# Routing tokens batch by batch inside the second attention of a transformer block on one Trainium2 core

## The chip, the cores and the metric

One core of a Trainium2 chip runs the whole program. The metric is device time in microseconds (us). The kernel before ran three times: 1836.88, 1831.79 and 1833.53 us, median 1833.53 us.

## The reference

The input x has 4 batches of 1024 tokens of 256 numbers. What is computed:

```
mod = silu(c) @ wmod                      # shifts, scales, gates; gates kept off zero
h   = layernorm(x)*(1+ca) + sa
x   = x + ga * attention1(h)              # causal, 16 heads, low-rank q and k/v, rotary positions
h   = layernorm(x)*(1+cb) + sb
Q,K,V of h                                # 16 heads, 8 numbers a head, not causal
ao  = softmax(Q K / sqrt(8)) V            # 128 numbers a token
mla = [ao, 0] @ o_w + o_b
probs = softmax(mla @ router_w + router_b)          # 8 experts
two largest per token, their weights normalised to sum 1
moe = sum over the 2 experts of weight * (gelu(mla @ w1[e] + b1[e]) @ w2[e] + b2[e])
out = x + gb * (h + 0.3 * moe)
```

An expert's first layer can be taken straight from `ao`: `mla @ w1[e] = ao @ (o_w[:128] @ w1[e]) + o_b @ w1[e]`. The kernel computes those folded weights on the chip.

## The kernel before, in words

The program is a row of stages, each of which writes its results to DRAM and the next reads them: `from_x` (first norm, q/k/v), `attention` a1, `between` (output projection, second norm, q/k/v), `attention` a2, `route`, `experts`. Each engine runs the stages' code in this order, by an order written out by hand; waits are on semaphores. SyncE (SP) issues nearly all DMAs, in order, and blocks at a wait.

**a2**, the second attention, works in 16 units (4 batches times 4 groups of 4 heads), u = 0 to 15. A unit has L = 16 steps (2 halves of 512 queries times 8 blocks of 128 keys). In a step TensorE computes four score tiles (L1012), ScalarE takes their exponential (L877), TensorE multiplies with V (L1055). The exponent needs the row maximum first, and that is found by computing all scores once more: 32 "looks" per unit. In a look TensorE makes a pair of 128x512 tiles (L976) in one of two bank pairs of PSUM and VectorE reduces them to maxima (L908). The looks of unit u+2 are spread over the steps of units u and u+1, two a step; those of unit 0 stand in a prologue ahead of the first step, and eight more items behind them (seven looks of unit 1 and the turn of unit 0). Once per unit, in step 12, comes a "turn": VectorE closes the maxima (L915), TensorE transposes them into a bank pair of the looks (L991), VectorE splits them in two bf16 rows (L923, L925), and SP copies these into Q (L812). The order on TensorE around a turn: look, scores of the next step, turn, more scores (L1012), V product, then the next look.

**route** starts when a2 is over. For 8 tiles of 512 tokens: SP loads the attention output and its reciprocal denominators (L1561, L1562), VectorE multiplies them (L1663), TensorE computes router logits (L1778) and transposes the tile to token rows (L1783), ScalarE copies the rows (L1643). Then VectorE runs one chain of small dependent instructions over all 32 token blocks at once, 128x256 elements each (L1681 to L1757): softmax, the two largest, their shares, a count per expert, and each token's slot in one list in which the experts' tokens lie behind each other, rounded up to 512. TensorE counts with two matmuls (L1803, L1804). GpSimd (POOL) then scatters the token rows to their slots in the DRAM buffer `xs` with 64 indirect DMAs (L1634). Beside this, `fold` computes the folded first-layer weights of the 8 experts: SP loads w1, TensorE multiplies it with o_w (L1792, L1795), ScalarE rounds (L1651), VectorE takes the rest (L1762, L1765), SP stores both.

**experts** runs 23 tiles of 512 rows: SP loads an expert's weights (L1890 to L1893, the expert's number read from SBUF) and a tile of rows from `xs` (L1900, a fixed address). The rows of the first tile wait for all 64 scatters (`sent`). `xs` is filled with blank rows by one DMA that ScalarE issues when `from_x` is over (L1485), 6.07 MB.

## Time and profile before

| what | us |
|---|---|
| median of three runs | 1833.53 |
| time of the profiled execution | 1836.5 |
| its span | 1834.7 |
| prologue of a2, first maxima | 750.6 to 786.9 |
| a2, last V product ends | about 1439 |
| first scatter of `route` | 1482.15 |
| first TensorE instruction of `experts` | 1567.18 |

In the span TensorE is busy 85%, VectorE 76%, ScalarE 62%, GpSimd 15%. Times in rows are us from the start of the span. The engine names are PE (TensorE matmul), PEld (its weight load), DVE (VectorE), ACT (ScalarE), POOL (GpSimd), SPq (SyncE issuing a DMA). The granted clock of TensorE is 1.00 at 2.4 GHz and 0.50 at 1.2 GHz.

### The profile page before, as it was taken

To read this page: it belongs to the slowest core of one execution; us is meant where nothing else is said; L and a number is where in the kernel's file an instruction comes from. 1 tells how busy PE (TensorE), PEld (TensorE's weight loads), DVE (VectorE), ACT (ScalarE), POOL (GpSimd) and SP (SyncE) were. 2 spreads that over 40 slices of the span, in tenths; PEclk is the share of its full clock that TensorE was granted. 3 is DMA by queue.
4 is the path that set the end of the run, shared out by engine and by line. 5 is a ranking of instruction groups with operands and counts; after the bars stand their busy time and mean duration, and the time that the engine had idled before them with its cause. 6 is when DMAs were issued, how large, how long until landed. Compare 5 with 4: busy or idle time off the path is not lost.

```text
span 1834.7 us, 32941 instructions
## 1 busy us (share of the span) xinstructions
PE 1564.3 (85%) x12240; PEld 711.5 (39%) x12240; DVE 1387.9 (76%) x2292; ACT 1146.4 (62%) x1730; POOL 266.3 (15%) x291
## 2 busy tenths in 40 slices
PE   6878999999999799589999999999998760799991
PEld 2333445454454477212222222222221410688880
DVE  5888888888887177899999999999993140455556
ACT  2552666666667444158888888888888400687880
POOL 2342310000000121000000000000000057244441
PEclk8885999999999899679999999999999786899995
DMA  3449652322321566311111111111101247377767
GB/s 116 124 122 302 194 131 53 77 65 60 76 51 23 154 208 192 105 42 28 30 30 41 37 28 28 31 30 30 29 8 56 76 165 291 126 250 243 248 216 289
DMA packets 195853, 202.04 MB, mean 110 GB/s; under 512 B 93730, under 2 KB 154168, under 8 KB 191732
## 3 DMA queue, kind: packets, MB, share of 16 engines
q1 hardware_dynamic: 174956, 164.74, 31.2%
q0 software_dynamic: 8768, 28.98, 4.3%
q10 hardware_dynamic: 11976, 6.26, 1.4%
q8 instruction: 98, 1.61, 0.4%
q14 instruction: 55, 0.45, 0.1%
HBM read 124.99 MB, written 74.39 MB: 109 GB/s over the span
## 4 chain that ended last, share of the span: by engine, by line
PE 24%; DVE 21%; issue 4%; POOL 3%; DMA 3%; ACT 2%; SPq 1%; ACTq 0%; POOLq 0%; DVEq 0%
DVE a_peak L908 19%; PE bank L1055 7%; PE bank L1012 5%; PE bank L2062 4%; POOL xs L1634 3%; PE bank L976 2%; DMA p_b<-b 2%; PE bank L2063 2%; ACT a_prob L877 1%; PE bank L2048 1%; PE bank L2049 1%; PE bank L2050 1%; ACT a_out L867 1%; DVE p_pair L2025 1%; DVE p_pair L2027 1%
## 5 line engine op out<-in xcount | busy, mean ns | idle before, releaser
L877 ACT ACTIVATE a_prob<-bank 128x512 f32<-128x512 f32 (+3 forms) x1152 | 822.4, 764 | 327.5 <-PE bank L1012 176.7
L908 DVE TENSOR_REDUCE a_peak<-bank 128x2 f32<-128x1024 f32 x512 | 600.8, 1218 | 26.5 <-PE bank L976 17.3
L1012 PE MATMUL bank<-a_Q,a_K 50*128 50x512 bf16 (+7 forms) x2560 | 493.9, 349 | 31.3 <-ACT a_prob L877 15.8
L976 PE MATMUL bank<-a_K,a_Q 48*128 48x512 bf16 (+3 forms) x1792 | 470.9, 377 | 51.0 <-DVE a_peak L908 27.7
L1055 PE MATMUL bank<-a_prob,a_V 128*9 128x512 f32 (+4 forms) x3584 | 431.1, 553 | 5.3 <-ACT a_out L867 3.8
L910 DVE TENSOR_REDUCE a_peak<-bank 128x1 f32<-128x512 f32 (+3 forms) x768 | 376.8, 550 | 65.4 <-PE bank L983 44.2
L1012 PEld LDWEIGHTS bank<-a_Q,a_K 50*128 50x128 bf16 (+1 forms) x2560 | 152.7, 94 | 391.6 <-ACT a_prob L877 310.5
L976 PEld LDWEIGHTS bank<-a_K,a_Q 48*128 48x128 bf16 x1792 | 112.6, 94 | 277.4 <-DVE a_peak L910 125.1
L2062 PE MATMUL bank<-p_weights,p_hidden 128*128 128x512 f32 x368 | 133.7, 396 | 0.1
L1926 POOL DMA_INDIRECT ys<-p_y,p_to x92 | 96.3, 1047 | 136.7 <-DVE p_y L2005 122.3
L983 PE MATMUL bank<-ident,mask_qk 64*128 64x64 bf16 x1024 | 107.1, 194 | 0.0
L2063 PE MATMUL bank<-p_weights,p_hidden 128*128 128x256 f32 x368 | 103.8, 282 | 0.0
L1997 DVE TENSOR_TENSOR p_hidden<-p_g,p_hidden 128x512 fp32r<-128x512 f32 x92 | 63.4, 689 | 48.3 <-ACT p_hidden L1945 48.1
L983 PEld LDWEIGHTS bank<-ident,mask_qk 64*128 64x128 bf16 x1024 | 88.6, 99 | 28.7 <-issue 4.6
L1610 POOL MEMSET p_rank<- 128x1 f32 x8 | 0.3, 92 | 678.4 <-DMA p_rden<-rden 678.4
L1055 PEld LDWEIGHTS bank<-a_prob,a_V 128*9 128x9 f32 (+1 forms) x3584 | 56.9, 91 | 77.0 <-issue 65.6
L1941 ACT ACTIVATE p_g<-bank,p_b 128x512 f32<-128x512 f32 x92 | 63.3, 688 | 24.3 <-PE bank L2050 21.0
L2062 PEld LDWEIGHTS bank<-p_weights,p_hidden 128*128 128x128 f32 x368 | 69.5, 189 | 16.6 <-ACT p_g L1941 0.6
L1020 PE MATMUL bank<-ident,mask_kq 64*128 64x64 bf16 x1024 | 75.6, 189 | 0.0
L1634 POOL DMA_INDIRECT xs<-p_row,p_slot x64 | 61.4, 960 | 89.0 <-issue 89.0
L1020 PEld LDWEIGHTS bank<-ident,mask_kq 64*128 64x128 bf16 x1024 | 66.2, 95 | 19.2 <-issue 1.0
L2063 PEld LDWEIGHTS bank<-p_weights,p_hidden 128*128 128x128 f32 x368 | 69.7, 189 | 3.5
(233 smaller groups left out, 1476.5 us busy)
## 6 DMA issues: line engine op xcount, KB each, us to landing
p_weights<-wcat SPq DMA_DIRECT2D x23, 1536.0 KB
q<-p_part SPq DMA_DIRECT2D x24, 384.0 KB, 3.2
p_x<-in_L_attn_x SPq DMA_DIRECT2D x16, 512.0 KB, 6.1
wcat<-pre_cut POOLq DMA_DIRECT2D x8, 1024.0 KB, 6.1
p_pair<-ys SPq DMA_DIRECT2D x16, 512.0 KB, 10.5
a_Q<-q SPq DMA_DIRECT2D x96, 64.0 KB
a_Q<-q SPq DMA_DIRECT2D x32, 192.0 KB
a_K<-k SPq DMA_DIRECT2D x192, 32.0 KB
```

The source lines that it names most:

```text
L877: act.activation(prob[s % 2][:, items[0]:items[-1] + 1, off:], scores[:, at:at + len(items), off:], ACT.Exp, scale=scale).then_inc(exp_don ...
L908: dve.tensor_reduce(peak[:, :, l, i, c], look[:, at:at + 2, 0:n], AX.X, ALU.max).then_inc(look_read.sem, 1)
L910: dve.tensor_reduce(peak[:, rs[0], l, i, c:c + 1], look[:, at, 0:n], AX.X, ALU.max).then_inc(look_read.sem, 1)
L976: mm = pe.matmul(look[:, bank[r], 0:n], Q[g][0][rows, l, i * P:(i + 1) * P], K[g][0][rows, l % KL, c * TILE:c * TILE + n], start=True, sto ...
L983: mm = pe.matmul(look[:, bank[r], cols], pr.mask_qk[half, x, :], pr.ident16[half, :], start=False, stop=(x == 1))
L1012: mm = pe.matmul(scores[:, bank[x], off:], K[g][e][rows, x // 2 % KL, kb * P:(kb + 1) * P], Q[g][e][rows, x // 2, t * TILE + off:(t + 1) * ...
L1020: mm = pe.matmul(scores[:, bank[x], cols], pr.mask_kq[half, y, :], pr.ident16[half, :], start=False, stop=(y == 1))
L1055: mm = pe.matmul(acc[32 * j:32 * j + width + 1, off:], w, prob[s % 2][:, j, off:], start=(kb == 0), stop=(s == ends[t]), skip_group_check= ...
L1634: pool.indirect_dma_start(out=pr.xs, out_offset=bass.IndirectOffsetOnAxis(ap=slot[c][:, n:n + 1], axis=0), in_=row[:, n, :], in_offset=Non ...
L1926: pool.indirect_dma_start(out=pr.ys, out_offset=bass.IndirectOffsetOnAxis(ap=to[j % 3][:, s:s + 1], axis=0), in_=y[j % 2][:, s, :], in_off ...
L2062: pe.matmul(ybank[n % 3], hid[j % 2][f][:, 0, cols], w2, start=(f == 0), stop=False, skip_group_check=True)
L2063: pe.matmul(ybank[n % 3][:, 0:E], hid[j % 2][f][:, 1, cols], w2[:, 0:E], start=False, stop=False, skip_group_check=True)
```

## The change

1. Batches 0, 1 and 2 are routed inside a2 by a `Guest`. Tiles of batch b: SP loads them at unit 4b+4 behind the shift; POOL multiplies; in the turns of units w = 4b+6 and 4b+7 (emitted in step 12 of unit w-1) TensorE transposes the tile and computes its logits in the turn's bank pair, and ScalarE copies both out in step 13; in the turn w = 4b+8 TensorE counts. VectorE's chain for the batch, `choose`, has 32 instructions on 128x64 elements or less, dealt out over unit 4b+7: 3 in step 0, 3 in each of steps 5 to 11, 4 in steps 14 and 15. POOL scatters the batch when the chain is over. Batch 3 keeps the old place, behind a2.
2. In `xs` each expert has room for all 4096 tokens, so a slot depends only on the tokens before it. `experts` reads each tile's address from SBUF. The blank fill covers 33280 rows in place of 11776, 17.6 MB in place of 6.2 MB.
3. The folding of w1 is done in a2's prologue: one matmul behind each of the 32 looks. ScalarE copies three times per expert, POOL does the two additions that VectorE did, SP's loads and stores stand in front of the first shift (for experts 0 to 5) and of the loads for units 2 and 3.

```diff
+QUEUE = S // P
+ROWS = NX * TOK + TILE
-        self.xs = dram("xs", [SLOTS, ROW], F32)
+        self.xs = dram("xs", [ROWS, ROW], F32)
@@ attention
-    uses = [... for u in range(B * UPB + 1) for m in order
+    uses = [... for u in range(B * UPB + (2 if guest else 1)) for m in order
@@ attention, SP
-            shift(0, 0)
+            if guest:
+                guest.start(sp, lambda: shift(0, 0))
...
                     shift(*after(b, g))
+                if guest:
+                    guest.after_shift(sp, u, out_written)
@@ attention, ACT
+                        if guest and n == 0:
+                            guest.act(act, u, s, L, pair_of)
@@ attention, DVE
                     for v, m in due_in(u, s):
                         use(v, m)
+                    if guest:
+                        guest.dve(dve, u, s, L)
@@ attention, PE
                     if w == TURN:
                         pe.wait_ge(rows_made.sem, rows_made.at(v, 2))
+                        if guest:
+                            guest.freed(pe, v)
...
+                if guest:
+                    guest.pe(pe, u, pair_of(u), lambda pe: pe.wait_ge(rows_made.sem, ...))
...
             for m in range(NL):
                 look_for(0, m)
+                if guest:
+                    guest.fold(pe, m)
@@ route
+    def choose(dve, b, spot):
+        dve.wait_ge(row_ready.sem, 2 * TPB * (b + 1) - 1)
+        dve.tensor_tensor(logit[:], logit[:], each(pr.rb[:]), ALU.add).then_inc(step.sem, 1)
+        yield
+        after("bias")
+        dve.tensor_reduce(best[:], logit[:], AX.X, ALU.max).then_inc(step.sem, 1)
+        yield
...
+    def scatter(pool, b):
+        pool.wait_ge(row_ready.sem, 2 * TPB * (b + 1))
+        pool.wait_ge(step.sem, step.after(b, "slot1"))
+        for n in range(b * QUEUE, (b + 1) * QUEUE):
+            for x in range(2):
+                pool.indirect_dma_start(out=pr.xs, ...)
+    def turn_tile(pe, n, transposed, sums, clear):
+        k = n % TPB
+        pe.wait_ge(on_ready.sem, on_ready.at(n, 1))
+        for i in range(BLK):
+            pe.transpose(transposed[:, i * P:(i + 1) * P], on[k][:, i * P:(i + 1) * P], pr.ident[:])
+        clear(pe)
+        for i in range(BLK):
+            mm = pe.matmul(sums[:, i * NX:(i + 1) * NX], on[k][:, i * P:(i + 1) * P], pr.wr[:], ...)
+        mm.then_inc(turned.sem, 1)
+    def count(pe, b, to):
+        pe.wait_ge(step.sem, step.after(b, "chosen"))
+        for d in range(QUEUE + 1):
+            pe.matmul(to[:, d * NX:N], ones[:], flat[:, 0:N - d * NX], start=(d == 0), stop=False)
+        pe.matmul(to, below[:], flat, start=False, stop=True).then_inc(counted, 1)
+    class Guest:
+        def task(self, w):
+            b, n = divmod(w - UPB - 2, UPB)
+            return (b, n) if 0 <= b < LAST and n < 3 else None
+        def start(self, sp, shift):
             for e in range(NX):
+                if e == NX - 2:
+                    shift()
+                if e + 2 < NX:
+                    load_w1(sp, e + 2)
                 store_w1(sp, e)
                 if e + 2 < NX:
+                    load_b1(sp, e + 2)
+        def fold(self, pe, m):
+            e, n = divmod(m, 2 * EC)
...
+        def act_start(self, act):
+            for e in range(NX):
+                ...
+                act.copy(cut[k][:, 0, :], folded[k]).then_inc(w1_read.sem, 1)
+                ...
+                act.copy(whole[:], folded[k]).then_inc(w1_read.sem, 1)
+                ...
+                act.copy(b1_sum[:], folded_b).then_inc(w1_read.sem, 1)
+        def act(self, act, u, s, L, pair):
+            w = u + 1
+            t = self.task(w)
+            if s == L - 3 and t and t[1] < TPB:
+                read_tile(act, ...)
+            elif s == L - 3 and t:
+                act.wait_ge(counted, t[0] + 1)
+                act.copy(spot[:]..., pair(w)[:, 1, 0:(QUEUE + 1) * NX]).then_inc(spotted, 1)
+        def dve(self, dve, u, s, L):
+            b, n = divmod(u - UPB - 3, UPB)
+            if n or not 0 <= b < LAST:
+                return
...
+            for _ in range(3 if s == 0 or 4 < s < L - 4 else 4 if s >= L - 2 else 0):
+                next(self.chain)
+        def pool(self, pool):
+            for e in range(NX):
+                ...
+                pool.tensor_tensor(cut[k][:, 1, :], whole[:], cut[k][:, 0, :].bitcast(F32), ALU.subtract)...
+                pool.tensor_tensor(b1[k][:], b1_sum[:], b1[k][:], ALU.add)...
+            ...
+            for b in range(LAST):
+                for k in range(TPB):
+                    pool.tensor_tensor(on[k][:], o[k][:], rden[k][:], ALU.mult).then_inc(on_ready.sem, 1)
+                scatter(pool, b)
@@ experts, SP
-                sp.dma_start(row[k][:], pr.xs[j * TILE:(j + 1) * TILE, :]...)
+                at = sp.value_load(base_at[0:1, j:j + 1], min_val=0, max_val=NX * TOK)
+                sp.dma_start(row[k][:], pr.xs[bass.ds(at, TILE), :]...)
```

## Rows read from the trace of the kernel before

**Rows 1.** Windows: us from:to, length, busy of PE, PEld, DVE, ACT, POOL, PEclk, DMA share, GB/s
```profile
140.00:150.00 10.00, 9.15 (x50) 3.81 (x51) 9.77 (x21) 0.00 (x0) 4.72 (x4) 0.50 1.07 311
...
190.00:200.00 10.00, 9.56 (x154) 5.61 (x147) 8.56 (x22) 5.30 (x9) 4.71 (x4) 1.00 0.41 140
...
760.00:770.00 10.00, 5.29 (x20) 0.85 (x18) 10.00 (x10) 0.00 (x0) 0.00 (x0) 0.50 0.00 0
...
1200.00:1300.00 100.00, 94.11 (x647) 20.88 (x643) 96.16 (x89) 84.31 (x126) 0.00 (x0) 1.00 0.15 36
...
1488.00:1492.00 4.00, 3.68 (x4) 1.17 (x4) 0.00 (x0) 0.00 (x0) 3.09 (x4) 0.50 0.87 271
...
1510.00:1520.00 10.00, 7.58 (x16) 1.86 (x16) 3.01 (x6) 1.17 (x2) 7.66 (x8) 1.00 0.59 212
```

**Rows 2.** Chain of waits in order of time: start us, us, what
```profile
750.61 36.30 DVE a_peak L908 x32
...
1306.20 1.22 DVE a_peak L908
...
1346.39 1.22 DVE a_peak L908
```

**Rows 3.** VectorE by line in one unit of a2, 1305.9 to 1346.1 us
```profile
L908 DVE TENSOR_REDUCE a_peak<-bank 128x2 f32<-128x1024 f32 x33 | 38.9, 1219 | 1.6 <-PE bank L976 1.0
```

**Rows 4.** Timeline of ScalarE in unit 15, which has no looks: copies after steps 0, 8
```profile
1401.59 0.58 ACT L867 COPY a_out<-bank 128x512 f32<-128x512 f32 x1
...
1421.09 0.58 ACT L867 COPY a_out<-bank 128x512 f32<-128x512 f32 x1
```

**Rows 5.** Timeline around one turn of a2
```profile
1351.60 0.27 PE L991 MATMUL bank<-ident,a_top 128*32 128x128 f32 x1 [0.69 <-DVE a_top L915]
1351.80 0.39 PE L1012 MATMUL bank<-a_Q,a_K 50*128 50x512 bf16 x2
...
1353.00 0.28 DVE L925 TENSOR_TENSOR a_top_lo<-bank,a_top_hi 32x128 bf16<-32x128 f32 x1
...
1353.74 4.73 DVE L908 TENSOR_REDUCE a_peak<-bank 128x2 f32<-128x1024 f32 x4 [0.46 <-PE bank L976]
```

**Rows 6.** Timeline of the folding in route, and of GpSimd in between
```profile
704.52 1.26 POOL L1234 TENSOR_TENSOR p_gwout<-p_wout,p_gate 128x512 f32<-128x512 f32 x1
...
1488.32 3.78 PE L1792 MATMUL bank<-p_w,woT 128*128 128x512 f32 x4 [11.60 <-DMA p_b<-in_L_ffn_b]
...
1510.35 1.98 PE L1792 MATMUL bank<-p_w,woT 128*128 128x512 f32 x4 [1.06 <-DMA p_b<-in_L_ffn_b]
...
1512.26 1.88 PE L1795 MATMUL bank<-p_w,ob 128*1 128x512 f32 x4
...
1515.22 1.98 PE L1792 MATMUL bank<-p_w,woT 128*128 128x512 f32 x4 [1.08 <-DMA p_b<-in_L_ffn_b]
```

**Rows 7.** Timeline from route's tiles to the first matmul of experts
```profile
1449.99 1.09 PE L1783 MATMUL bank<-ident,p_on 128*128 128x128 f32 x4
...
1450.88 1.72 PE L1778 MATMUL bank<-wr,p_on 128*128 128x8 f32 x8
...
1464.92 0.42 DVE L1681 TENSOR_REDUCE p_best<-p_logit 128x32 f32<-128x256 f32 x1
...
1477.95 0.21 DVE L1732 TENSOR_REDUCE p_size<-p_over 128x8 f32<-128x64 f32 x1
...
1482.15 1.12 POOL L1634 DMA_INDIRECT xs<-p_row,p_slot  x1 [69.78 <-issue]
...
1561.86 0.95 POOL L1634 DMA_INDIRECT xs<-p_row,p_slot  x1 [0.30 <-issue]
...
1567.18 1.09 PE L2036 MATMUL bank<-ident,p_row 128*128 128x128 f32 x4 [48.17 <-DMA p_row<-xs]
```

**Rows 8.** DMA issue of the blank rows, and its queue (packets, MB, share)
```profile
xs<-blank ACTq DMA_DIRECT2D x1, 6072.0 KB, 51.8
q10 hardware_dynamic: 11976, 6.26, 1.4%
```

More of the change, by code:

```diff
@@ L638, in from_x, with attention @@
     return start_dve, start_pe, emit
-def attention(pr, place, name, earlier, q, k, v, o, sums, rden, width, causal, scale):
+def attention(pr, place, name, earlier, q, k, v, o, sums, rden, width, causal, scale, guest=None):
     nc = pr.nc
@@ L667, in attention @@
     due[-1].append(order[-1])
-    uses = [(u - 1 if m == TURN else u, m) for u in range(B * UPB + 1) for m in order
+    uses = [(u - 1 if m == TURN else u, m) for u in range(B * UPB + (2 if guest else 1)) for m in order
             if (u > 0 if m == TURN else u < B * UPB)]
@@ L927, in use @@
             def use(u, m):
-                (rows(u) if m == TURN else peaks(u, m))
+                if m != TURN:
+                    peaks(u, m)
+                elif u < B * UPB:
+                    rows(u)
             for m in range(NL):
@@ new lines, in act @@
+        def act(self, act, u, s, L, pair):
+            w = u + 1
+            t = self.task(w)
+            if s == L - 3 and t and t[1] < TPB:
+                read_tile(act, t[0] * TPB + t[1], pair(w)[:, 1, :], pair(w)[:, 0, P:P + BLK * NX])
+            elif s == L - 3 and t:
+                act.wait_ge(counted, t[0] + 1)
+                act.copy(spot[:].rearrange("p n e -> p (n e)"), pair(w)[:, 1, 0:(QUEUE + 1) * NX]).then_inc(spotted, 1)
+            if s == 4 and t and t[1] == TPB:
+                b = t[0]
+                act.wait_ge(step.sem, step.after(b, "even"))
+                act.activation(prob[:], logit[:], ACT.Exp).then_inc(exps, 1)
@@ L1798, in _ @@
-            pe.wait_ge(row_ready.sem, row_ready.at(TILES - 1, 1))
-            fold(0)
-            fold(1)
-            pe.wait_ge(made, NX + 9)
-            pe.wait_ge(step, 18)
-            pe.matmul(blocks, ones[:], chosen[:].rearrange("p e n -> p (e n)"), start=True, stop=True)
-            pe.matmul(intra, below[:], chosen[:].rearrange("p e n -> p (e n)"), start=True, stop=True).then_inc(counted, 1)
-            for e in range(2, NX):
-                fold(e)
-        return owner, owner_at, spare, placed, sent
@@ L1810, in route @@
-    return preload, resume, emit
+            for k in range(TPB):
+                turn_tile(pe, start + k, turned_on[k], logits[k], lambda pe: None)
+            count(pe, LAST, spots)
+        return owner, owner_at, base_at, spare, placed, sent
+    return guest, preload_w1, preload, resume, emit
 def experts(pr, place):
```

518 lines of the change are left out of this document (306 added, 212 removed).

## The prediction, made before the changed kernel was run

> **What bounds the kernel now.** I read the page's slices first, then the windows, the chain of waits, and the timelines at the places that the change touches.
>
> In the steady part of the second attention the windows show VectorE 96% busy, TensorE 94%, ScalarE 84% and GpSimd idle [rows 1]. The chain of waits runs over VectorE's peaks there, one unit every 1346.39 - 1306.20 = 40.19 us [rows 2]. In one unit VectorE has 38.9 us of them, counted as 33, and only 1.6 us of idle time before them [rows 3]. Unit 15 has no looks, and still needs 1421.09 - 1401.59 = 19.5 us for 8 steps, 39.0 us a unit [rows 4]: the loop of TensorE and ScalarE is only 1.2 us a unit behind VectorE. So whatever VectorE gets on top costs its full length, and whatever holds TensorE or ScalarE up costs almost all of it.
>
> Behind the attention nothing overlaps with anything large. The chain of small VectorE instructions starts at 1464.92, the first scatter at 1482.15, the 64th at 1561.86, and the first matmul of the experts at 1567.18 [rows 7]. The scatters come every (1561.86 - 1482.15) / 63 = 1.265 us, and TensorE waits for the rows that long. That is the stretch that the change attacks; it pays in the attention.
>
> **The change, part by part.** Sums are made against the profiled execution, 1836.5 us with a span of 1834.7 us, 3.0 us above the median of 1833.5 us. I take the sum as a difference and put it on the median.
>
> 1. Tail, scatters. 48 of 64 scatters leave the stretch behind the attention: 48 x 1.265 = 60.7 us less. Those of batches 0 and 1 lie beside units 8 and 12, where POOL is idle [rows 1]. Batch 2's chain ends near the end of unit 15, so its 16 scatters (20 us) run on until some 17 us behind the attention's end (about 1439); batch 3's slots are ready about 30 us behind it, so they don't queue.
>
> 2. Tail, tiles and chain. Two tiles in place of eight stand ahead of the chain. A tile takes TensorE 1.09 + 1.72 us, at 1.2 GHz there, some 2.4 us with overlap [rows 7], but the loads of the last two batches and not TensorE set much of the pace; I take two tiles, 4.7 us less (bounds 0 and 6 x 2.4 = 14). The chain took 17.2 us to the first scatter. Now it has 32 instructions on 64 elements. The reduction of 256 elements takes 0.42 us, that of 64 takes 0.21 us [rows 7]; 31 x 0.23 with the hand-over, 0.8 us for ScalarE's exponential and 0.9 us to POOL make 9.0 us: 8.2 us less. The expert tables (13 small instructions) come behind the slots and beside the scatters.
>
> 3. Tail, the way to the rows. The address of the first tile is read on SP between the last scatter's landing and the load. No row shows such a read alone; the whole way from the last scatter to the matmul, its landing, the issue and the load, takes 1567.18 - 1561.86 = 5.3 us [rows 7], and I take 1 us for the read (bounds 0 and half of that way, 2.7). The three weight loads now run beside the 16 scatters and not beside 64, so the last scatter and the first row load share the DMA engines with them: 1.5 us (bounds 0 and 5.3, the same way doubled). Tail in all: -60.7 - 4.7 - 8.2 + 1 + 1.5 = -71 us (bounds -83 and -61).
>
> 4. VectorE's chains in units 7 and 11. 32 x 0.21 = 6.7 us a batch, less some for the eight instructions that depend on nothing just before them: 6.5 us, and VectorE is the bound there, so +13 us for two. Below: the idle 1.6 us a unit takes some, 2 x 5 = 10. Above: at 256 elements' price of 0.42 us, 2 x 13.4 = 27. The third batch's chain is in unit 15, where VectorE has no looks: nothing, and if that cover were gone, 6.5 us more.
> The row says that a quarter of the elements costs half the time, so four small chains cost more than one large. The Trainium skill, page VectorE: DVE Perf Modes, section on the TRN2 errata, says the same as a rule against such a split: an SBUF latency is paid per instruction, many small tiles pay it each time. Its table's 58 + elements cycles would give an estimate of 0.127 us and 2 x 4.1 = 8 us here; its measured 151 + elements gives 0.224 us and 2 x 7.2 = 14 us, which the row's 0.21 us bears out.
>
> 5. The turns with a tile: six (w = 6, 7, 10, 11, 14, 15). Before, TensorE goes on with scores 0.20 us after the turn's transposition, at 1351.80 [rows 5]. Now it transposes the tile (1.09 us at 1.2 GHz for four [rows 7], about half at 2.4 GHz, which is granted here [rows 1]), and then waits until VectorE has split the maxima, 1353.00 + 0.28 [rows 5]; the logits of the tile take another 0.9 us (1.72 halved). It goes on at 1354.25: 2.45 us later, and the next look, which VectorE was already waiting 0.46 us for [rows 5], comes as much later. ScalarE's two copies (0.58 us for a 128x512 [rows 4], 0.2 for the small one) stand in front of the next exponential, and the look after the next waits for them; the 1.2 us of slack of that loop takes this up in the unit. 6 x 2.45 = +15 us. Bounds: 6 x 1.4 = 8 us if only TensorE's own work counts, 6 x 3.6 = 22 us if ScalarE's copies add.
>
> 6. The three counting turns: ten matmuls of at most 72 columns, about 1 us with their weight loads, behind the same turn, and a copy of 0.2 us: +3 us (bounds 0 and 6).
>
> 7. The prologue. VectorE's 32 peaks fill 36.30 us, 1.13 us each [rows 2]; TensorE is granted 0.50 and has 5.29 us of work in 10 us, for 10 looks [rows 1]. Folding gives it, per expert, 1.98 + 1.88 = 3.86 us at 2.4 GHz, 3.78 us for the first of the two parts at 1.2 GHz [rows 6]. With four looks at 0.26 us that is 4.9 us per expert at 2.4 GHz against VectorE's 4 x 1.13 = 4.5 us: 39.4 us for eight, 3 us more. The clock starts at 0.50; in the tail it was at 0.50 when the folding matmuls began to come densely (1488 to 1492) and stood at 1.00 from 1510 to 1520 with TensorE busy in 76% of the time [rows 1, 6], so I expect it to rise within the first two experts, with 3 us lost: +6 us. Beside it: ScalarE, idle there, 3 x 0.58 us an expert [rows 4]; POOL two additions of 1.26 us or less [rows 6]; SP one expert per 1515.22 - 1510.35 = 4.87 us as in the tail [rows 6], also 39 us. So three engines stand near the same pace, and the first shift (put ahead of the last two stores) is on time. Loads for units 2 and 3 come later by the last stores, some 10 us, and are first used in step 12 of unit 0, some 30 us on. Bounds: 0, and at 1.2 GHz throughout 32 x (0.53 + 1.9) = 78 us, +41 us.
> Folding in the tail goes away from SP, TensorE and VectorE, but lay beside the scatters: nothing.
>
> 8. The blank rows. 6.26 MB took 1.4% of the span of all 16 engines, 26 us; 17.6 MB take 72 us, 46 us more [rows 8]. The fill is issued at about 136 and lands 51.8 us later [rows 8], in a stretch with a DMA share over 1.0, against 0.41 once it is over [rows 1]. It will go on over some 60 to 90 us of the first attention, beside loads with units of slack and the shifts of the maxima, which are issued four steps ahead of their use. I take +2 us (bounds 0 and 46, all of it).
>
> Sum: -71 + 13 + 15 + 3 + 6 + 2 = -32 us, 1833.5 - 32 = 1801.5, say **1802 us**.
>
> **The rivals.**
>
> A. The turns are hidden: VectorE works through looks that are ready, and catches up. For it: ScalarE's 84% and TensorE's 94% leave some room [rows 1]. Against: the 0.46 us of waiting at the turn [rows 5], so nothing is ready there. Then items 5 and 6 cost 5 us and not 18: 1789 us.
>
> B. The guest costs more than its own work, because after each disturbance two loops with 1.2 us of slack between them [rows 2, 4] have to fall into step again; and instructions of the chain, standing between peaks, delay TensorE's release of bank pairs. Then a turn costs 4 us and a chain 10: 24 + 20 + 3 in place of 31, and the prologue 12: 1802 + 16 + 6 = 1824 us.
>
> C. TensorE stays at 1.2 GHz in the prologue, as it does there now [rows 1]: item 7 costs 41 us and not 6, 1837 us, no gain. It is decided at 750 to 760: a granted clock that stays at 0.50 after ten looks. Against it stands the clock of the folding in the tail [rows 1].
>
> D. The blank fill holds up the first attention; the other side. Its place is 188 to 280, its mechanism the transfers between units that all share 16 engines: the shifts, four steps ahead of their use, and the round trip of the denominators, for which VectorE waits in order. For it: the share over 1.0 while the fill runs [rows 1]. Against: those transfers are small. It decides once they take longer than those four steps. If all 46 us come through, 1802 + 44 = 1846 us, slower.
> The measured share says that the fill takes what the others leave. The Trainium skill, page DMA: Bandwidth & Descriptors, section Issuing engines are not separate DMA queues, states that DMAs of all issuing engines interleave on the same 16 engines, so that a fill issued by ScalarE is not out of SP's way; by it alone rival D stands, and its price is the one above.
>
> That the change does not do what it says would be batch 2's scatters ending behind batch 3's slots; the 13 us between them make that unlikely, and it would cost up to 10 us, inside the range.
>
> **How the numbers follow.** My forecast gets 0.53, A 0.20, B 0.18, C 0.04, D 0.05 in part or whole. A measurement of this kernel tells 0.3%, 5.5 us, from no change. Forecast, A and B are all faster; C and a partial D lie near none; a full D is slower: faster 0.91, same 0.03, slower 0.06. The range reaches beyond A's 1789, since the tail's bound is 9 us further, and a little beyond B: 1783 to 1828 us. It leaves C and D out, and a tenth on the other side.
>
> **What would show it.** The windows of the prologue: 36 us of peaks become 40 to 45, the clock above 0.9 from its second quarter. The period of the peaks: 40.2 us in a unit without guest, 42.6 with a tile's turn, 47 to 48 in units 7 and 11. After the end of the attention the first expert matmul follows in 57 us and not 128, with 16 scatters on the chain of waits. The first attention's length within 3 us of before. The prediction is wrong if units with a guest keep 40 us (A) or reach 46 with a turn alone (B), if the peaks of the prologue stretch beyond 60 us (C), or if the first attention grows by over 10 us (D).

## The result, and the profile after

The change makes the kernel faster: 1813.9 us median of 17 runs (1806.1 to 1831.5) against 1833.7 us of the kernel before in the same series, a ratio of 0.9894 with a 95% interval of 0.9874 to 0.9914. Two later series of six runs gave 1815.7 and 1811.4 us, ratios 0.9892 (0.9842 to 0.9941) and 0.9834 (0.9786 to 0.9882). The profiled execution took 1808.1 us with a span of 1806.3 us, 28.4 us less than the span before. The forecast was 1802 us, 12 us too low, with the time inside its range.

To see where the 28.4 us are, I read in both timelines when ScalarE starts each of its 66 copies of `a_out` (33 in each attention, at fixed steps of each unit). The differences between those starts cut the span into stretches that hold the same work in both kernels:

```
us                                        before   after   difference  forecast
up to the first copy                       170.1   171.0     +0.9  \
first attention, copies 1 to 33            448.8   460.2    +11.4  /   +2
base part and prologue of the second       178.4   187.0     +8.6      +6
second attention, units 0 to 14            604.3   628.8    +24.5     +31
second attention, unit 15                   37.8    37.8      0         0
from the last copy to the end              395.3   321.6    -73.7     -71
span                                      1834.7  1806.3    -28.4     -32
```

(The rows are rounded, so they add up to within 0.1.) The windows of the kernel after, with the columns of [rows 1]:

```profile
190.00:200.00 10.00, 8.77 (x125) 4.21 (x125) 8.15 (x19) 4.59 (x8) 4.72 (x4) 1.00 1.18 296
...
230.00:240.00 10.00, 5.89 (x56) 3.34 (x60) 3.13 (x6) 3.76 (x5) 1.18 (x2) 0.50 1.15 330
...
765.00:770.00 5.00, 5.00 (x11) 0.87 (x10) 2.72 (x3) 1.07 (x2) 1.26 (x1) 0.60 1.09 376
770.00:780.00 10.00, 10.00 (x32) 2.21 (x30) 9.26 (x8) 3.30 (x6) 3.89 (x4) 1.00 0.67 246
...
980.60:1020.80 40.20, 37.58 (x260) 8.44 (x258) 38.52 (x37) 33.62 (x52) 2.55 (x27) 1.00 0.21 59
1107.40:1150.44 43.04, 37.93 (x268) 8.51 (x266) 41.63 (x64) 34.15 (x53) 0.00 (x0) 1.00 0.13 30
```

The first two lines answer to 190:200 in [rows 1], where the DMA share was 0.41. Now it is 1.18, still 1.15 at 230:240, and there VectorE and TensorE stand idle: 3.13 and 5.89 us busy of 10, and the granted clock is down to 0.50. At 770:780, which answers to 760:770 before, TensorE has no idle time left, at 2.4 GHz. The last two lines are unit 4, without a guest, and unit 7, with a chain and a counting turn: 40.20 and 43.04 us.

The DMA issues of the page have the fill of the blank rows: 17,160 KB, landed after 134.6 us, where [rows 8] had 51.8 us (the profile's KB are 1024 bytes, so these are the 17.6 MB):

```profile
xs<-blank ACTq DMA_DIRECT2D x1, 17160.0 KB, 134.6
```

And the chain of waits of the kernel after (start us, us, what) in four places:

```profile
193.54 5.91 DMA a_Q<-a_top_lo
...
204.49 5.67 DMA den<-a_out
...
227.83 6.23 DMA a_Q<-a_top_lo
...
241.41 6.87 DMA den<-a_out
...
757.31 5.26 DMA p_w<-in_L_ffn_w
762.61 2.08 PE bank L1807 x2
...
1512.03 0.95 POOL xs L1739
...
1530.97 3.89 DMA xs<-p_row,p_slot
1535.77 2.85 DMA p_row<-xs
1538.75 1.10 PE bank L2224 x4
```

In the first attention small transfers stand on the chain, 6 us each: the shifts of the maxima (`a_Q<-a_top_lo`) and the denominators on their way out (`den<-a_out`). The chain of the kernel before is not followed back that far, so what compares the two is the view of waits from 165 to 300 us (us in total, times, longest): how long TensorE's weight loads stood still for a shift, in the kernel before and then after.

```profile
PEld bank L1012 <- DMA a_Q<-a_top_lo: 0.7, 1, 0.7
```

```profile
PEld bank L1041 <- DMA a_Q<-a_top_lo: 8.5, 3, 6.2
```

The prologue waits for the first expert's weights. In the tail the last 16 scatters stand alone, from 1512.03 to 1530.97, where [rows 7] had 64 from 1482.15 to 1561.86.

### The profile page after: what moved, and what is told of

It reads as the page before. It is cut to its first block, busy times and chain, and to the rows that moved or that the text cites. A ratio compares the mean times of both kernels' runs of the same rounds, so it can differ in the third digit from the quotient of the medians.

```text
span 1806.3 us, 33273 instructions
## 1 busy us (share of the span) xinstructions
PE 1558.0 (86%) x12278; PEld 704.4 (39%) x12278; DVE 1383.6 (77%) x2362; ACT 1157.7 (64%) x1760; POOL 294.1 (16%) x321
## 4 chain that ended last, share of the span: by engine, by line
PE 39%; DVE 30%; DMA 9%; issue 6%; SPq 3%; ACT 2%; POOL 2%; DVEq 0%; ACTq 0%; POOLq 0%
DVE a_peak L927 19%; PE bank L1088 12%; PE bank L1041 11%; PE bank L1002 7%; DMA ys<-p_y,p_to 6%; DVE a_peak L929 5%; ACT a_prob L894 1%; PE bank L2250 1%; SPq L771 1%; PE bank L1807 1%; POOL ys L2114 1%; DMA a_Q<-a_top_lo 1%; PE bank L1009 1%; PE bank L1809 1%; POOL xs L1739 1%
## 5 line engine op out<-in xcount | busy, mean ns | idle before, releaser
L1041 PE MATMUL bank<-a_Q,a_K 50*128 50x512 bf16 (+7 forms) x2560 | 498.9, 352 | 37.4 <-ACT a_prob L894 14.9
L1002 PE MATMUL bank<-a_K,a_Q 48*128 48x512 bf16 (+3 forms) x1792 | 466.0, 371 | 42.7 <-DVE a_peak L927 18.9
L2133 ACT CAST p_hidden<-p_g 128x512 fp32r<-128x512 f32 x92 | 57.2, 621 | 7.6
## 6 DMA issues: line engine op xcount, KB each, us to landing
xs<-blank ACTq DMA_DIRECT2D x1, 17160.0 KB, 134.6
```

The lines of the kernel that those rows point to most:

```text
L1002: mm = pe.matmul(look[:, bank[r], 0:n], Q[g][0][rows, l, i * P:(i + 1) * P], K[g][0][rows, l % KL, c * TILE:c * TILE + n], start=True, sto ...
L1041: mm = pe.matmul(scores[:, bank[x], off:], K[g][e][rows, x // 2 % KL, kb * P:(kb + 1) * P], Q[g][e][rows, x // 2, t * TILE + off:(t + 1) * ...
```

## The experiments

All were timed in three series, each beside its own runs of the kernel before (medians 1838.1, 1835.6 and 1835.8 us). "The kernel after" is the changed kernel.

```
                          median us  (range)           runs   ratio to before
kernel after, series 1      1815.7  (1812.2 - 1833.9)    6    0.9892
kernel after, series 2      1811.4  (1803.9 - 1817.3)    6    0.9834
before_blank                1853.8  (1850.5 - 1858.3)    8    1.0068
blank_pieces                1796.6  (1794.6 - 1798.6)    6    0.9772
blank_pieces, again         1795.7  (1790.8 - 1802.8)    5    0.9781
w1_first                    1815.1  (1805.5 - 1818.3)    6    0.9867
logits_later                1828.9  (1809.1 - 1834.8)   13    0.9947
chain_double                1817.8  (1811.4 - 1830.3)    6    0.9899
best (three edits)          1814.5  (1794.5 - 1819.5)    6    0.9843
tile_ahead                  1799.4  (1796.9 - 1802.6)    5    0.9786
ahead_pieces                1797.5  (1786.9 - 1809.2)    6    0.9764
later_warm                  1827.0  (1799.4 - 1838.6)   12    0.9924
```

(The ratio is not exactly the quotient of the medians, since some runs lie far to one side: 3 of the 13 runs before in series 1 lie at 1853 to 1855 us. For later_warm it is the quotient of the means of all twelve runs.)

Where an edit is worth less than the runs scatter, I read it from the copies of `a_out` in its profiled execution:

```
us                   first att.  prologue  units 0-14  unit 15   a turn with a tile costs (w = 6, 7, 10, 11, 14, 15)
before                 448.8      178.4     604.3       37.8     -
after                  460.2      187.0     628.8       37.8     2.5  3.7  2.5  3.7  2.5  2.4
after, series 1        464.4      185.6     633.2       40.1     5.2  2.5  2.5  3.8  2.6  6.4
after, series 2        463.8      187.0     633.2       40.1     5.2  2.5  2.5  3.7  2.5  6.4
before_blank           466.4      178.3     604.3       37.8     -
blank_pieces           451.1      186.0     628.5       37.8     3.7  2.5  2.5  3.7  2.6  2.4
blank_pieces, again    450.0      185.9     628.7       37.8     2.5  3.8  2.5  3.7  2.6  2.4
w1_first               462.9      187.5     629.9       37.8     3.8  3.6  2.5  3.8  2.6  2.4
logits_later           461.9      187.2     632.5       37.8     3.7  3.4  2.1  3.8  4.2  4.7
chain_double           460.1      185.8     638.9       37.8     3.7  2.5  5.2  2.5  5.3  3.7
best                   453.1      187.6     631.5       54.0     2.1  2.1  3.3  3.8  4.2  6.2
tile_ahead             462.1      188.3     619.1       37.8     1.0  1.0  1.0  1.5  1.5  1.0
ahead_pieces           452.0      186.5     620.3       56.5     1.0  1.0  1.0  1.5  1.5  1.0
later_warm             461.5      186.3     634.7       47.8     3.7  3.4  2.1  3.8  4.2  7.0
```

("Prologue" is the stretch from the last copy of the first attention to the first of the second. A turn's cost is the interval between copies that holds it, less the 20.75 us of the same interval without one.)

**The kernel after, twice more.**

> The changed kernel unchanged, as the measure for the other three of this series. Expected: 1814 us median, and a profiled execution whose first attention is again about 12 us longer than before (eleven of them within its first four units), whose prologue of the second attention is 8 to 9 us longer, whose second attention is about 24 us longer in its units and whose tail is about 74 us shorter.

> The changed kernel unchanged, as the measure for the other three of this series: 1814 us median.

The first attention took 464.4 and 463.8 us, 15 us more than before, so the 11.4 us of the first profile were the lower end. The tail was as before. New is unit 15: in both profiles the last turn costs 6.4 us in place of 2.4, and unit 15 takes 40.1 us. More on that under the clock.

**before_blank: the large fill alone, in the kernel before.**

```
-        self.xs = dram("xs", [SLOTS, ROW], F32)
+        self.xs = dram("xs", [ROWS, ROW], F32)
...
-                      blank[:].unsqueeze(1).broadcast_to([P, SLOTS // P, ROW])).then_inc(pr.blank_out, 16)
+                      blank[:].unsqueeze(1).broadcast_to([P, ROWS // P, ROW])).then_inc(pr.blank_out, 16)
```

> The kernel before, with the array of expert rows enlarged to 33,280 rows and all of them filled with blanks in one transfer (17.6 MB in place of 6.3), nothing else. Theory (the fill holds up the shifts of the maxima and the round trips of the denominators, since all share the 16 DMA engines): the first attention grows by 11 to 12 us, all of it in units 0 to 3, and the kernel by 11 to 12 us, to about 1845 us. Rival (the fill takes what the others leave, and the 12 us come from something else that the change moved): 0 to +2 us.

Measured: 1853.8 against 1838.1 us, +15.7 us (ratio 1.0068, 1.0028 to 1.0108). Its first attention takes 466.4 us, +17.6, all of it in the first six intervals between copies (units 0 to 2), and the prologue and the second attention are as before. Its weight loads stood still for a shift for 9.5 us. The window at 230:240 of this kernel, beside 9.76 us of TensorE and 8.75 of VectorE in the kernel before:

```profile
230.00:240.00 10.00, 2.95 (x25) 1.27 (x23) 2.12 (x5) 0.93 (x1) 3.00 (x2) 0.58 1.13 331
```

So the larger fill by itself is enough for the whole loss of the first attention. The theory had the mechanism and was low by a third on the size.

**blank_pieces: the same fill, in 13 transfers over 13 units.**

```
-        act.dma_start(pr.xs.rearrange("(n p) r -> p n r", p=P),
-                      blank[:].unsqueeze(1).broadcast_to([P, ROWS // P, ROW])).then_inc(pr.blank_out, 16)
...
+    def fill(act, i):
+        n = ROWS // P // PIECES
+        rows = pr.xs.rearrange("(n p) r -> p n r", p=P)[:, i * n:(i + 1) * n, :]
+        act.dma_start(rows, blank[:].unsqueeze(1).broadcast_to([P, n, ROW])).then_inc(pr.blank_out, 16)
...
+                    if causal and s == 2 and 1 <= u <= PIECES:
+                        pr.fill(act, u - 1)
```

> The changed kernel, with the fill of the blank rows cut into 13 pieces of 1.35 MB, issued by ScalarE in step 2 of units 1 to 13 of the first attention. Theory (one long backlog of the DMA engines is what holds up the shifts): each piece is some 6 to 8 us of transfers, gone before the next shift is late, so the 12 us come back: 1800 to 1803 us. Rival (the sheer volume costs what it costs, wherever it is): the 12 us are spread over 13 units, and the time stays within 3 us of the changed kernel's.

> The changed kernel with the fill of the blank rows in 13 pieces, a second time, to tell whether its runs lie close together (1794.6 to 1798.6 us in the first six, against 1804 to 1834 us for the changed kernel). If the fill in one piece is what spreads the runs: again 1794 to 1799 us. If the spread comes from the clock at the last turn, which the pieces don't touch: some of its runs at 1800 to 1815 us.

Measured: 1796.6 and 1795.7 us, 15 to 19 us below the kernel after. The first attention falls to 451.1 and 450.0 us, 9 to 14 us less than in the three profiles of the kernel after and 1 to 2 us above before, with the same 17.6 MB. The same window as above, and then the row of the DMA issues:

```profile
230.00:240.00 10.00, 9.76 (x142) 5.28 (x142) 8.94 (x18) 6.27 (x10) 0.57 (x1) 1.00 0.99 255
```

```profile
xs<-blank ACTq DMA_DIRECT2D x13, 1320.0 KB, 8.2
```

A piece lands after 8.2 us. The DMA share in that window is 0.99, hardly less than the 1.15 of the kernel after, and VectorE is busy 8.94 us and not 3.13. From 165 to 300 us the weight loads stand still for a shift once, for 2.2 us (1.3 in the second profile), and no longer for 8.5. So the number of bytes alone doesn't cost the time. Together with before_blank this settles that the large fill in one transfer, under way for over 100 us, makes the first attention's loss. The edit does two things at once, though: it cuts the fill, and it spreads it over 13 units. Whether pieces issued all at once would help is not shown. The medians fall by more than the first attention does. A part of this is the stretch up to the first copy, which takes 164.4 to 172.0 us over all profiles, with 168.1 and 164.4 here. In these eleven runs the time stays below 1803 us; five of the 29 runs of the kernel after lie above 1825. With eleven runs I can't tell whether the pieces have a part in that.

**w1_first: the first expert weights loaded earlier.**

```
-            a2_first(sp, written)
             p5_first(sp)
+            a2_first(sp, written)
```

> The changed kernel, with the loads of the first two experts' first-layer weights issued ahead of the second attention's own first loads, in place of behind them. Theory (TensorE waits 2 us for the first expert's weights at 762, and its clock rises later for it): the prologue shortens by 2 to 4 us, 1810 to 1812 us. Rival (the prologue is bound by the pace of folding and looks together, and its own first loads come later by what the weights take): 0 to +2 us.

Measured: 1815.1 us, and the stretch "prologue" is 187.5 us, as without the edit. But that doesn't settle it for the rival. The first folding of the kernel after, and that of w1_first, in the timeline of TensorE:

```profile
762.61 2.08 PE L1807 MATMUL bank<-p_w,woT 128*128 128x512 f32 x2 [2.03 <-DMA p_w<-in_L_ffn_w]
```

```profile
763.83 1.16 PE L1807 MATMUL bank<-p_w,woT 128*128 128x512 f32 x2
```

The wait for the weights is gone, and from TensorE's first look to the first copy it takes 56.4 us against 57.8 to 58.0 in the three profiles of the kernel after: about 1.5 us less. What hides it is that the base part ended later: the first look stands 131.1 us behind the last copy of the first attention, against 127.9 to 129.1 there (and 131.3 in the kernel before, 132.5 in tile_ahead, which has no edit at that place). Whether the edit or chance moves it, these runs don't show.

**The turns: logits_later and tile_ahead.** A turn with a tile in the kernel after, in the timeline, to be read beside [rows 5]:

```profile
1051.26 0.27 PE L1018 MATMUL bank<-ident,a_top 128*32 128x128 f32 x1 [0.48 <-DVE a_top L934]
1051.37 0.60 PE L1754 MATMUL bank<-ident,p_on 128*128 128x128 f32 x4
...
1052.66 0.28 DVE L944 TENSOR_TENSOR a_top_lo<-bank,a_top_hi 32x128 bf16<-32x128 f32 x1
...
1053.00 1.06 PE L1757 MATMUL bank<-wr,p_on 128*128 128x8 f32 x8 [1.03 <-DVE a_top_lo L944]
...
1053.99 0.39 PE L1041 MATMUL bank<-a_Q,a_K 50*128 50x512 bf16 x1
...
1055.93 2.36 DVE L927 TENSOR_REDUCE a_peak<-bank 128x2 f32<-128x1024 f32 x2 [2.98 <-PE bank L1002]
```

TensorE goes on with scores 2.73 us after the transposition of the maxima began (0.20 before), and VectorE waits 2.98 us for its next look (0.46 before). The intervals say +2.5 us. One edit moved the wait for the split and the logits' matmuls behind the product with V (`pay`):

```
-        clear(pe)
         for i in range(BLK):
             mm = pe.matmul(sums[:, i * NX:(i + 1) * NX], ...)
...
                     mm.then_inc(pv_done.sem, 1)
+                    if guest:
+                        guest.pay()
```

> The changed kernel, with the four matmuls of a guest tile's logits, and the wait for VectorE's split of the maxima that stands ahead of them, moved behind the next product with V of the same step. Theory (the turn costs what TensorE stands still for that wait, 1.0 us, and part of the logits' own work): a turn with a tile costs 1.3 us in place of 2.5, six of them 7 to 8 us less, and VectorE's idle time at the turn falls from 3.0 to about 1.8 us. Rival (the cost of a turn is all TensorE's own work, wherever it stands): 0 to -2 us.

This missed. A turn costs 2.1 us where the clock stays up (w = 10), 0.4 less than before and not 1.2; VectorE's idle time is only spread over three looks (1.88 + 0.57 + 1.70 us in the turn at 1050, in which the clock also falls). The median is 1828.9 us all the same. The profiled execution is the shortest of the 13, at 1809.1 us with a mean granted clock of 0.941; the others have 0.921 to 0.929. So the clock is the likely reason, but no profile shows where they lose the time. The other edit puts the tile's transpositions and logits ahead of the wait for the maxima; ScalarE waits for the split before it reads the tile:

```
                 emptied(u, TURN)
+                if guest:
+                    guest.pe_tile(pe, u, pair_of(u))
                 if u < B * UPB:
                     pe.wait_ge(topped.sem, topped.at(u, 1))
...
+                            if s == L - 3 and guest.task(u + 1):
+                                act.wait_ge(rows_made.sem, rows_made.at(min(u + 1, B * UPB - 1), 2))
```

> The changed kernel, with a guest tile's transpositions and logits put ahead of TensorE's wait for the unit's maxima (before, they stood behind the transposition of the maxima, the logits also behind VectorE's split of them). ScalarE waits for that split before it reads the tile. Theory: TensorE stands idle for 0.9 us there, which now covers part of the 1.66 us of the tile's work, and the wait for the split is gone, so a turn costs some 0.8 us in place of 2.5: six of them -10 us, 1803 us. Rival (TensorE catches up after the turn whatever the order, or VectorE's next looks are what comes late): -3 us or less.

Measured: 1799.4 us (1796.9 to 1802.6), and units 0 to 14 take 619.1 us, 9.7 less than the 628.8 of the first profile. A turn costs 1.0 us in four cases and 1.5 in two. The timeline of that turn in tile_ahead:

```profile
1053.78 0.66 PE L1758 MATMUL bank<-ident,p_on 128*128 128x128 f32 x4
...
1055.08 0.27 PE L1022 MATMUL bank<-ident,a_top 128*32 128x128 f32 x1
1055.28 0.39 PE L1045 MATMUL bank<-a_Q,a_K 50*128 50x512 bf16 x1
...
1057.22 4.83 DVE L929 TENSOR_REDUCE a_peak<-bank 128x2 f32<-128x1024 f32 x4 [1.24 <-PE bank L1004]
```

The score follows 0.20 us behind the transposition of the maxima again, and VectorE waits 1.24 us.

**chain_double: a dummy addition behind each instruction of the chain in units 7 and 11.**

```
                 next(self.chain)
+                if b < 2:
+                    dve.tensor_tensor(twice[self.n % 4][:], each(pr.rb[:]), each(pr.rb[:]), ALU.add).then_inc(doubled, 1)
```

> The changed kernel, with a dummy VectorE addition of 128x64 behind each of the 32 instructions of the routing chain in units 7 and 11 (64 more instructions). At 0.21 us each they are 13.4 us of VectorE's time. Theory of the prediction (VectorE is the bound in these units, every instruction costs its length): +13 us. Rival (the chain was partly hidden, since units 7 and 11 have it and a turn, and VectorE waits there for TensorE): +4 to +8 us.

Unit 7 grows by 2.8 us over the same unit of the kernel after, unit 11 by 2.0: 4.7 us for 64 instructions that are shown with 0.21 us each. (The medians differ by 6.5 us, but its turns at w = 10 and 14 cost 5.2 us in that profile, so I go by the units.) That is a number of the rival's range, but not for its reason. The timeline of VectorE from the first instruction of the chain to the peak behind its last one, in the kernel after first:

```profile
1109.40 0.22 DVE L1638 TENSOR_TENSOR p_logit<-p_logit,rb 128x64 f32<-128x64 f32 x1
...
1122.36 2.35 DVE L927 TENSOR_REDUCE a_peak<-bank 128x2 f32<-128x1024 f32 x2
1124.62 0.22 DVE L1656 TENSOR_TENSOR p_tmp<-p_tmp,p_rank 128x64 f32<-128x64 f32 x1
1124.87 0.22 DVE L1659 TENSOR_REDUCE p_best<-p_tmp 128x8 f32<-128x64 f32 x1
1125.12 0.23 DVE L1662 TENSOR_TENSOR p_first<-p_tmp,p_best 128x64 f32<-128x64 f32 x1
1125.27 2.35 DVE L927 TENSOR_REDUCE a_peak<-bank 128x2 f32<-128x1024 f32 x2
...
1150.92 4.61 DVE L927 TENSOR_REDUCE a_peak<-bank 128x2 f32<-128x1024 f32 x4
```

and in chain_double:

```profile
1104.02 0.22 DVE L1640 TENSOR_TENSOR p_logit<-p_logit,rb 128x64 f32<-128x64 f32 x1
...
1119.54 0.22 DVE L1658 TENSOR_TENSOR p_tmp<-p_tmp,p_rank 128x64 f32<-128x64 f32 x1
1119.67 0.22 DVE L1872 TENSOR_TENSOR p_twice<-rb 128x64 f32<-128x64 f32 x1
1119.81 0.21 DVE L1661 TENSOR_REDUCE p_best<-p_tmp 128x8 f32<-128x64 f32 x1
...
1148.30 6.92 DVE L927 TENSOR_REDUCE a_peak<-bank 128x2 f32<-128x1024 f32 x6
```

An instruction that needs the one just before it starts 0.25 us behind it; one that doesn't starts after 0.13 us. The dummies stand mostly in that gap: the real instructions are 0.27 us apart with them and 0.25 without. So 32 dummies don't give VectorE 6.7 us more to do. From 1109.40 to 1150.92 it is 41.52 us, from 1104.02 to 1148.30 it is 44.28: 2.8 us more, and the unit grows by those 2.8. In unit 11 it is 1.9 us more, and the unit grows by 2.0. VectorE had no slack left in these units, and all that it got on top was paid in full, as the theory says; only its size was wrong. That VectorE waits there for TensorE, as the rival has it, the run does not show.

**The clock in the guest's units.** The kernel after spreads over 30 us from run to run. The timeline of its first profile at the turn that ends unit 14 (w = 15):

```profile
1434.80 0.27 PE L1018 MATMUL bank<-ident,a_top 128*32 128x128 f32 x1 [0.91 <-DVE a_top L934]
...
1435.76 1.06 PE L1757 MATMUL bank<-wr,p_on 128*128 128x8 f32 x8 [0.25 <-DVE a_top_lo L944]
...
1437.28 1.05 PE L1088 MATMUL bank<-a_prob,a_V 128*9 128x512 f32 x8
```

and that of the profile in series 1, the same kernel:

```profile
1439.08 0.27 PE L1018 MATMUL bank<-ident,a_top 128*32 128x128 f32 x1 [0.91 <-DVE a_top L934]
...
1440.03 1.06 PE L1757 MATMUL bank<-wr,p_on 128*128 128x8 f32 x8 [0.25 <-DVE a_top_lo L944]
...
1441.56 1.49 PE L1088 MATMUL bank<-a_prob,a_V 128*9 128x512 f32 x8
```

Up to here the two agree to 0.01 us. Then the product with V takes 1.05 us in one and 1.49 in the other. The windows of the second:

```profile
1440.00:1445.00 5.00, 4.80 (x27) 1.66 (x31) 0.67 (x3) 3.23 (x6) 0.00 (x0) 0.70 0.09 18
1445.00:1450.00 5.00, 4.23 (x20) 0.36 (x12) 0.00 (x0) 3.08 (x5) 0.00 (x0) 0.50 0.01 3
...
1465.00:1470.00 5.00, 3.71 (x25) 0.80 (x25) 3.35 (x17) 4.42 (x9) 0.00 (x0) 1.00 0.00 0
```

TensorE runs at 1.2 GHz from 1442 to about 1463 and then at 2.4 again, which costs 6.3 us there (4.0 up to the copy that starts unit 15, 2.3 behind it). The earlier turns do the same on a smaller scale: they cost 2.5 us where the clock stays up and 3.7 or 5.2 where it falls for some microseconds (to 0.59 from 1096 to 1100 us in the kernel after, to 0.50 from 1058 to 1062 in its profile of series 1). So a part of the runs' spread is the granted clock. To force it I put more work at that turn, in the kernel with the late logits, where 12 of 13 runs lie above 1824 us:

```
                 emptied(u, TURN)
+                if guest and u == B * UPB - 1:
+                    for i in range(2):
+                        pe.matmul(pair_of(u)[:, 1, :], pr.ident[:], guest.filler, start=True, stop=True, ...)
```

> The kernel with the logits behind the product with V (logits_later, 1829 us with one run of 13 at 1809), with two matmuls of 128x512 in float32 put ahead of the wait for the maxima in the turn that ends unit 14 alone; their result is overwritten by the tile's transpositions. Theory (the time is set by whether the granted clock falls at that turn, where TensorE has little but small matmuls, and the 20 us are unit 15 at 1.2 GHz): with more work at that turn the clock stays at 2.4 GHz and the runs come to 1808 to 1812 us. Rival (the fall has another cause, or the late logits hold the loop up by themselves): still about 1828 us.

This missed too: 1827.0 us, and in its profile the clock falls at that turn and unit 15 takes 47.8 us. Two more matmuls don't keep the clock up there. Three of the twelve runs lie at 1799 to 1814 us, against one of 13 without them, too few to say that they change anything.

**The combinations.**

> The changed kernel with three edits: the fill of the blank rows in 13 pieces, the logits of guest tiles behind the product with V, and the first expert weights loaded first. If the edits add up: -12 - 7 - 2 = -21 us, 1793 us. If the fill costs by volume and the turn by TensorE's work, it stays at 1808 to 1814 us.

> The same edit as in tile_ahead, and the fill of the blank rows in 13 pieces. If the two add up: 1797 - 10 = 1787 us. If the order at the turn gives nothing: 1796 us.

best: one run at 1794.5 us, the value of the sum, five at 1812 to 1820. ahead_pieces: three runs at 1786.9, 1788.5 and 1790.6 us, the value of the sum, and three at 1804.5 to 1809.2. Both profiled executions are of the longer ones, and their time is in unit 15: 54.0 and 56.5 us in place of 37.8. The windows of ahead_pieces there:

```profile
1420.00:1430.00 10.00, 7.43 (x49) 1.66 (x49) 0.35 (x2) 9.02 (x15) 0.00 (x0) 1.00 0.06 13
1430.00:1435.00 5.00, 3.96 (x16) 0.48 (x14) 0.00 (x0) 3.32 (x6) 0.00 (x0) 0.62 0.06 12
...
1445.00:1455.00 10.00, 8.70 (x36) 0.94 (x33) 0.00 (x0) 6.11 (x9) 0.00 (x0) 0.50 0.07 9
```

Here the last turn is 13 us past and costs 1.0 us, and the clock falls at 1431, in the plain loop of unit 15, where TensorE has no looks (7.43 us busy of the 10 before). So the turn isn't the only place where it can fall. It stays at 0.50 until past the end of the attention: 56.5 - 37.8 = 18.7 us, close to the distance between the means of the two groups of runs, 17.6 us. No run of the faster group was profiled, so that they are the ones without this fall is inferred.

The kernel with the fill in pieces (1796.5 us over eleven runs) and the one with the tile ahead (1799.4) beat the kernel before and the change in every run. Both edits together give the lowest times, 1787 to 1791 us, but in half of the runs only.

## Why the prediction was right, and where it missed

1 to 3, the tail: -71 forecast, -73.7 measured. The first scatter of the last batch stands 27.3 us behind the last copy of the attention (1484.72 to 1512.03) and stood 42.8 us behind it before (1439.39 to 1482.15): 15.5 us less, where I had 4.7 + 8.2 = 12.9 (the terms of the new chain add up to 8.8 us and not to 9.0). The scatters took 79.7 us from first to last, now 18.9: 60.8, as forecast (60.7). From the last scatter to the first expert matmul it was 5.3 us and is 1538.75 - 1530.97 = 7.8: the +2.5 that I gave to the read of the address and to contention. Batch 2's scatters end at 1499.5, 12.5 us before batch 3's begin; I had 13.

4, the chains in units 7 and 11: +13 forecast, 3.2 and 3.9 us measured with the counting turns of those units, so 5 to 7 us. This term was mis-sized by half or more. Two things in it were too large. The chain was shorter than 6.5 us: the dependent instructions stand 0.25 us apart, but the last of a group and the independent ones hold VectorE for only 0.07 to 0.15 us. Three dependent ones between peaks take 0.65 us (1124.62 to 1125.27), and the ten groups of unit 7 take 5.3 us together. And the slack of VectorE was larger than the 1.6 us idle that I read in [rows 3]. That row counts a peak at 1.219 us each, though the prologue's price is 36.30 / 32 = 1.134 [rows 2]. In a steady unit 32 x 1.134 = 36.3 us of peaks and 1.1 us of the four small instructions fill only 37.4 of 40.2: the slack was 2.8 us. 5.3 - 2.8 is 2.5 us, which would leave 0.7 and 1.4 us for the counting turns. The mechanism stands, as chain_double shows: once the slack is used up, each addition is paid in full. The Trainium skill, page VectorE: DVE Perf Modes, section on the TRN2 errata, says that the latency is exposed between instructions. The trace agrees, with a distinction: 0.25 us between dependent ones, 0.13 us between others. An estimate from its 58 + 64 cycles is 0.127 us, which is the distance of independent instructions here, and from its 151 + 64 cycles 0.224 us, which is the duration of one.

5, the turns with a tile: +15 forecast for six, at 2.45 us. Measured 2.4 or 2.5 where the clock stays up, so the mechanism and the size were right there, and 3.7 to 6.4 where it falls, which the forecast did not have. The sum of the six is 17.3 us in the first profile and 23.0 in the next. Of rival B (4 us a turn) this is the amount, not the cause: no turn disturbs the loops beyond its own length, as the intervals behind it are again 19.4 and 20.7 us.

6, the counting turns: +3 forecast. They can't be told from the chains in units 7 and 11, and the third costs nothing that the copies show.

7, the prologue: +6 forecast, +7.2 to +8.6 measured over the three profiles for the whole stretch. That hides a larger miss. From TensorE's first look to the first copy it is 57.8 to 58.0 us and was 47.1: +10.7 to +10.9. The 32 peaks take 47.4 us (760.69 to 808.08) in place of 36.3, beyond the 40 to 45 that I named as a sign. The base part ahead of them ended 2 to 3 us earlier than before, which is no term of mine and which no run explains. The clock rose within the first experts, as expected, with the window at 765:770 still at 0.60 and 770:780 at 1.00; rival C fell. Two terms were too low. The first expert's weights came late, 2.03 us of waiting in the first profile, which the sum did not have. And an expert costs more: I had 3.86 + 4 x 0.26 = 4.9 us. TensorE is busy 10.00 of 10 us and gives VectorE a look every 1.37 us behind L1807 and every 1.27 us behind L1809 (1.05 or 0.95 for two matmuls of the fold and 0.32 for the look, in the chain of waits), which is 5.3 us for four. That TensorE and not VectorE is the bound there was forecast.

8, the blank rows: +2 forecast, +12.3 measured up to the end of the first attention, and +16 to +18 in the other two profiles. This step failed, and it is rival D in part: the first attention grew by 11.4 to 15.6 us, over the 10 us that I had named as the sign of being wrong. I took as counter-argument that the shifts are small, and gave the whole rival 5%. The runs show that small transfers are the ones that suffer: 5.9 and 6.2 us for shifts and 5.7 and 6.9 for the denominators, one behind another in each unit while the fill lasts. The share of 1.07 at 140:150 and 0.41 afterwards [rows 1] was the warning, because it says that whatever is issued meanwhile has to queue. The Trainium skill, page DMA: Bandwidth & Descriptors, section Issuing engines are not separate DMA queues, says that DMAs of all issuing engines interleave; the trace agrees, as ScalarE's fill held up SP's transfers by 12 to 18 us in all. The fill itself landed 82.8 us later than before (134.6 in place of 51.8), where I had 46, and the loss is a fifth of that at most; that the loads with units of slack absorbed the rest is likely, but not shown.

The sum came out within 4 us of the profiled difference since item 8's miss (-10) and item 4's overestimate (+7) partly cancel. That closeness is luck, not a proof of the terms. The medians lie 20 to 24 us below before, less than the profiled 28.4 and 8 to 12 us less than the forecast 32. The profiles of the two later series, with 1816.0 and 1815.5 us, carry the difference to the first profile in the first attention (+4) and in clock falls in the second (about +7).

What stays open: why the granted clock falls in one execution and not in the next after the same instructions at the same distances, and whether the runs above 1850 us that the kernel before also has (8 of 64) are falls of the clock in its unit 15. No profile was taken of such a run; their mean granted clock is 0.912 to 0.918, against 0.924 to 0.933 in the others of the same three series.

## What to carry to other kernels

A fill or any other bulk transfer that nobody is waiting for can still delay everybody else: cut it into pieces and issue them along the work, which here brought back 9 to 14 us. When guest work is put into a tuned loop, place it ahead of a wait that is there already, not behind it, and read the slack of an engine from its unhindered pace (here 1.134 us a peak) rather than from its idle time in a loop where each instruction is shown longer. A test that adds dummy work shows what the engine really got to do only in its timeline: 0.21 us shown per dummy were 0.09 us here. Where TensorE's clock can take 19 us from one run and not from the next, compare intervals between fixed points of the work, and not only medians.

## What the runs showed of the hardware

- VectorE starts an independent instruction of 128x64 0.13 us behind the one before, though each is shown with 0.21 to 0.22 us; a dependent one starts after 0.25 us.
- A fill of 17.6 MB in one DMA was under way for 135 us, and small transfers on the chain of waits meanwhile took 5.7 to 6.9 us; the last denominators of the second attention (`den<-a_out` at 1486.79) took 1.67. The same bytes in 13 DMAs of 1.35 MB, one a unit, landed in 8 us each and left 1 to 2 us of the loss, at nearly the same DMA share in one window (0.99 against 1.15).
- The granted clock of TensorE fell to 1.2 GHz at the last turn for 21 us in one profile of the kernel after, and in the plain loop of unit 15 for over 50 us in ahead_pieces, with TensorE 7.43 us busy in the 10 before. In the first profile of the kernel after the same loop runs through at 2.4 GHz. Unit 15 takes 37.8 us there and 56.5 in ahead_pieces.
